# High-part products first in each chunk, a split first context tile, 28 warm-up pairs, and half of the last scaling with its store on ScalarE

**Trace summary.** The page is one execution under the profiler, slowest core; times in us unless marked ns, Lnnn a source line. Parts: engine busy times, 40 slices in busy tenths (PEclk is TensorE's granted clock), DMA queues, the critical chain, the costliest instruction groups (busy, mean ns, idle before and its releaser), DMA issues.

```text
span 448.3 us, 5146 instructions; the slowest of 8 cores (447.1 to 448.3 us)
## 1 busy us (share of the span) xinstructions
PE 435.6 (97%) x2012; PEld 317.4 (71%) x2012; DVE 333.9 (74%) x326; ACT 269.7 (60%) x314; POOL 33.6 (7%) x33
## 2 busy tenths in 40 slices
PE   9999999899999999999899999999999999999993
PEld 9777887577677766667677576686777777777773
DVE  2651672997699599889774656579987987987974
ACT  3540444878968984696226434257777777777750
POOL 0000000000000001000043253600000000000000
PEclk9999999999999999999999999999999999999997
DMA  7999504999999999899708172696999999999201
GB/s 226 287 346 332 205 1 159 293 340 335 339 354 334 341 336 338 273 317 344 281 1 280 45 238 105 201 327 238 338 341 330 335 352 347 347 348 318 106 1 37
DMA packets 19368, 116.74 MB, mean 260 GB/s; under 512 B 3412, under 2 KB 3740, under 8 KB 5904
## 3 DMA queue, kind: packets, MB, share of 16 engines
q1 hardware_dynamic: 19344, 116.41, 76.9%
HBM read 116.00 MB, written 0.41 MB: 260 GB/s over the span
## 4 chain that ended last, share of the span: by engine, by line
PE 85%; DVE 8%; ACT 3%; POOL 1%; issue 1%; POOLq 0%; DVEq 0%; ACTq 0%
PE PS L334 20%; PE PS L336 20%; PE PS L335 20%; PE PS L1171 4%; DVE LO L315 3%; PE PS L1403 3%; PE PS L1432 3%; PE PS L597 2%; PE PS L572 2%; POOL TOTAL L501 1%; PE PS L1379 1%; PE PS L1386 1%; PE PS L1387 1%; PE PS L1388 1%; ACT HI L308 1%
## 5 line engine op out<-in xcount | busy, mean ns | idle before, releaser
L315 DVE TENSOR_TENSOR LO<-RAW,HI 128x2048 fp32r<-128x2048 f32 x83 | 187.3, 2284 | 16.7 <-ACT HI L308 16.7
L308 ACT ACTIVATE HI<-RAW 128x2048 fp32r<-128x2048 f32 x83 | 158.4, 1916 | 51.2 <-PE PS L336 41.7
L334 PE MATMUL PS<-HI,XH 128*100 128x512 f32 x264 | 105.5, 400 | 3.1 <-DVE LO L315 3.1
L335 PE MATMUL PS<-HI,XL 128*100 128x512 f32 x264 | 103.7, 393 | 0.0
L336 PE MATMUL PS<-LO,XH 128*100 128x512 f32 x228 | 89.9, 394 | 0.0
L334 PEld LDWEIGHTS PS<-HI,XH 128*100 128x100 f32 x264 | 43.4, 164 | 21.3 <-issue 3.0
L335 PEld LDWEIGHTS PS<-HI,XL 128*100 128x100 f32 x264 | 43.5, 165 | 16.6 <-issue 0.2
L336 PEld LDWEIGHTS PS<-LO,XH 128*100 128x100 f32 x228 | 37.4, 164 | 15.4
L315 DVE TENSOR_TENSOR MORE_LO<-MORE_RAW,HI 128x2048 fp32r<-128x2048 f32 x16 | 37.4, 2339 | 2.0 <-ACT HI L308 2.0
L308 ACT ACTIVATE HI<-MORE_RAW 128x2048 fp32r<-128x2048 f32 x16 | 30.8, 1925 | 10.4 <-PE PS L336 10.4
L812 ACT ACTIVATE E<-PS 128x400 f32<-128x400 f32 (+2 forms) x28 | 14.1, 503 | 30.1 <-PE PS L1388 30.1
(11 more groups left out here) (162 smaller groups left out, 612.3 us busy)
## 6 DMA issues: line engine op xcount, KB each, us to landing
RAW<-weights_dram SPq DMA_DIRECT2D x89, 1024.0 KB, 9.9
MORE_RAW<-weights_dram SPq DMA_DIRECT2D x16, 1024.0 KB, 9.2
CR<-context_dram SPq DMA_DIRECT2D x8, 361.0 KB, 10.6
RAW<-weights_dram SPq DMA_DIRECT2D x4, 256.0 KB, 7.8
XT<-x_t_dram SPq DMA_DIRECT2D x1, 400.0 KB, 16.1
R<-x_dram SPq DMA_DIRECT2D x1, 400.0 KB
out_dram<-R SPq DMA_DIRECT2D x2, 200.0 KB
CX<-context_dram SPq DMA_DIRECT2D x1, 328.0 KB, 16.9
```

The source lines that it names most:

```text
L308: act.activation(c.HI[:, hi_slot(chunk), :], raw, ACT.Copy).then_inc(c.w_hi, 1)
L315: dve.tensor_tensor(low, raw, c.HI[:, hi_slot(chunk), :].bitcast(F32), ALU.subtract).then_inc(c.w_lo, 1)
L334: pe.matmul(out, xh, wh, start=first, stop=False, skip_group_check=True)
L335: pe.matmul(out, xl, wh, start=False, stop=False, skip_group_check=True)
```

**Timings so far.**

| what | value |
|---|---|
| time, median of 3 runs | 450.38 us (450.26 to 450.56) |
| profiled execution: time / span of its slowest core | 450.2 us / 448.3 us |
| TensorE matmul (PE) busy | 435.6 us, 97% of the span |
| VectorE (DVE) busy | 333.9 us, 74% |
| ScalarE (ACT) busy | 269.7 us, 60% |
| chain that ended last, by engine | PE 85%, DVE 8%, ACT 3% |
| DMA | 116.74 MB, mean 260 GB/s |

**Computes.**

```python
x = layernorm(x + retention(x, Wq, Wk, Wv, Wg, Wo, g_norm_weight))   # 8 heads, keys 128, values 256
x = layernorm(x + attention(x, ctx, wq, wk, wv, wo, wk_ctx, wv_ctx)) # 16 heads, 4 kv heads; the keys
                                                                     # are the 722 of ctx and the 100 of x
x = layernorm(x + (silu(x @ w_gate.T) * (x @ w_up.T)) @ w_down.T)    # hidden 4096
return x
```

**Modification.** In `chunk_product` without `between`, the products of all four blocks with the high weights run first, after a wait for the high part alone, and the four products with the low weights run behind a wait for the low part. The number of products is the same. The first context tile is loaded and copied to its high part in two pieces, of 384 and 338 columns. The warm-up has 28 pairs in place of 32. In the last layernorm VectorE computes a bias (minus mean times inverse root), scales the first half as before, and ScalarE scales the second half with that bias and issues its store itself. The diff, without the declarations of the new tile and semaphores:

```diff
@@ -49,7 +49,8 @@
 NEG = -1e30
 LATE = 256
 WARM_BANK = 3
-WARM_START, WARM_LN = 32, (17, 13)
+EARLY = 3 * P
+WARM_START, WARM_LN = 28, (17, 13)
 
 
 C_CTX = 0
...
@@ -349,10 +353,24 @@
 
 def chunk_product(c, pe, chunk, bank, xh, xl, first, last, between=None):
 
+    if between is not None:
+        for k in range(CK):
+            block_product(c, pe, chunk, k, bank, xh, xl, first, last)
+            between(k)
+        return
+
+
+    out = c.PS[0:T, bank, :]
+    wait_hi(c, pe, chunk)
     for k in range(CK):
-        block_product(c, pe, chunk, k, bank, xh, xl, first, last)
-        if between is not None:
-            between(k)
+        wh = weight(c, chunk, k)[0]
+        pe.matmul(out, xh(k), wh, start=first and k == 0, stop=False, skip_group_check=True)
+        pe.matmul(out, xl(k), wh, start=False, stop=False, skip_group_check=True)
+    wait_lo(c, pe, chunk)
+    for k in range(CK):
+        mm = pe.matmul(out, xh(k), weight(c, chunk, k)[1], start=False,
+                       stop=last and k == CK - 1, skip_group_check=True)
+    mm.then_inc(c.chunk_used, 1)
 
 
 def variance(c, dve, name, sums, scale, eps, rows, n):
@@ -439,7 +457,11 @@
         if k < CK:
             cols = slice(k * W, (k + 1) * W)
             sp.dma_start(c.RAW[:, 0, cols], c.weights[0, :, cols]).then_inc(c.first_in[k], 16)
-            sp.dma_start(c.CR[:, k, :], c.context[k]).then_inc(c.ctx_in[k], 16)
+            if k == 0:
+                sp.dma_start(c.CR[:, 0, 0:EARLY], c.context[0, :, 0:EARLY]).then_inc(c.half_in, 16)
+                sp.dma_start(c.CR[:, 0, EARLY:], c.context[0, :, EARLY:]).then_inc(c.ctx_in[0], 16)
+            else:
+                sp.dma_start(c.CR[:, k, :], c.context[k]).then_inc(c.ctx_in[k], 16)
         if k == CK - 1:
             load(1)
         if k >= CK:
@@ -469,10 +491,8 @@
     sp.dma_start(c.MASK[:], c.ahead).then_inc(c.mask_in, 16)
     for chunk in range(C_LATE + RAW_N, C_END):
         load(chunk)
-    for n in range(2):
-        sp.wait_ge(c.normed, 3 * 2 + n + 1)
-        sp.dma_start(c.out[:, n * W:(n + 1) * W],
-                     c.R[:, n * W:(n + 1) * W]).then_inc(c.out_stored, 16)
+    sp.wait_ge(c.normed, 3 * 2 + 1)
+    sp.dma_start(c.out[:, 0:W], c.R[:, 0:W]).then_inc(c.out_stored, 16)
     sp.wait_ge(c.out_stored, 32)
 
 
@@ -539,7 +559,12 @@
     dve.wait_ge(c.mv_done, i + 1)
     variance(c, dve, f"ln{i}", c.MV[:, 1:2], 1.0, 1e-5, T, 1)
     refine(c, dve, f"ln{i}", T, 1)
-    for lo, hi in ((lo * P, hi * P) for _, lo, hi in LN_TURN) if i < 2 else ((0, W), (W, D)):
+    if i == 2:
+        dve.wait_ge(c.newton, sum(newton_steps(x) for x in ROOTS))
+        dve.scalar_tensor_tensor(out=c.BIAS[:], in0=c.MV[:, 0:1], scalar=-1.0,
+                                 in1=c.ROOT[0:T, root_cols("ln2", 1)], op0=ALU.mult,
+                                 op1=ALU.mult).then_inc(c.bias_made, 1)
+    for lo, hi in ((lo * P, hi * P) for _, lo, hi in LN_TURN) if i < 2 else ((0, W),):
         r = c.R[:, lo:hi]
         dve.tensor_scalar(r, r, c.MV[:, 0:1], c.ROOT[0:T, root_cols(f"ln{i}", 1)], ALU.subtract,
                           ALU.mult).then_inc(c.normed, 1)
@@ -640,8 +665,12 @@
             act.activation(c.HI[:, 0, cols], c.RAW[:, 0, cols], ACT.Copy).then_inc(c.w_hi, 1)
         if k == CK:
             split_hi(c, act, 1)
+        if k == 0:
+            act.wait_ge(c.half_in, 16)
+            act.activation(c.CH[:, 0, 0:EARLY], c.CR[:, 0, 0:EARLY], ACT.Copy).then_inc(c.ctx_hi, 1)
+        at = slice(EARLY if k == 0 else 0, CTX)
         act.wait_ge(c.ctx_in[k], 16)
-        act.activation(c.CH[:, k, :], c.CR[:, k, :], ACT.Copy).then_inc(c.ctx_hi, 1)
+        act.activation(c.CH[:, k, at], c.CR[:, k, at], ACT.Copy).then_inc(c.ctx_hi, 1)
     split_hi(c, act, 2)
     split_hi(c, act, 3)
 
@@ -874,7 +903,12 @@
                 act.wait_ge(c.hid_turned, t + 1)
                 act.activation(c.HH[:, t % 2, :], c.PS[:, 6 + t % 2, 0:GT],
                                ACT.Copy).then_inc(c.hid_hi, 1)
-    layernorm_scalar(c, act, 2)
+    root(c, act, "ln2", T, 1)
+    act.wait_ge(c.bias_made, 1)
+    act.activation(c.R[:, W:D], c.R[:, W:D], ACT.Identity, bias=c.BIAS[:, 0:1],
+                   scale=c.ROOT[0:T, root_cols("ln2", 1)]).then_inc(c.late_normed, 1)
+    act.wait_ge(c.late_normed, 1)
+    act.dma_start(c.out[:, W:D], c.R[:, W:D]).then_inc(c.out_stored, 16)
 
 
 def rotate(dve, c, src, cos, sin, out1, out2):
@@ -900,7 +934,7 @@
                               c.HI[:, 0, cols].bitcast(F32), ALU.subtract).then_inc(c.w_lo, 1)
         if k == CK:
             vector_lo(c, dve, 1)
-        dve.wait_ge(c.ctx_hi, k + 1)
+        dve.wait_ge(c.ctx_hi, k + 2)
         dve.tensor_tensor(c.CL[:, k, :], c.CR[:, k, :], c.CH[:, k, :].bitcast(F32),
                           ALU.subtract).then_inc(c.ctx_lo, 1)
     vector_lo(c, dve, 2)
@@ -1166,8 +1200,10 @@
 
             for n, (made, part, w) in enumerate(((c.ctx_hi, c.CH, wh), (c.ctx_lo, c.CL, wh),
                                                  (c.w_lo, c.CH, wl))):
-                pe.wait_ge(made, k + 1)
+                pe.wait_ge(made, k + 1 + (k > 0 and n == 0))
                 for m in range(CB):
+                    if k == n == 0 and m * P == EARLY:
+                        pe.wait_ge(c.ctx_hi, 2)
                     mm = pe.matmul(c.PS[0:ROWS[m], m, :], part[:, k, m * P:m * P + ROWS[m]], w,
                                    start=k == n == 0, stop=False, skip_group_check=True)
             if k == CK - 1:
```

More of the change, by code:

```diff
@@ L141, in allocate @@
     c.SS = sb("SS", [P, CB * KV_N])
+    c.BIAS = sb("BIAS", [T, 1])
     c.STATS, c.MV = sb("STATS", [T, D // LATE, 6]), sb("MV", [T, 2])
@@ L188, in semaphores @@
         sem("xt_in"), sem("x_in"), sem("tables_in"), sem("mask_in"), sem("late_in"))
+    c.bias_made, c.late_normed = sem("bias_made"), sem("late_normed")
     c.out_stored, c.made, c.x_hi, c.x_lo = sem("out_stored"), sem("made"), sem("x_hi"), sem("x_lo")
@@ L225, in semaphores @@
     c.raw_in = [sem(f"raw_in{i}") for i in range(RAW_N + MORE_N)]
+    c.half_in = sem("half_in")
     c.first_in = [sem(f"first_in{k}") for k in range(CK)]
```

**Predicted.** TensorE, busy 97% of the span, was taken to bound the kernel. Order 2.6, warm-up 0.8 and tail 0.2 us sum to 3.6 us, less a little coming back, giving 446.9 us, range 445.8 to 448.8.

**After the run.** Run time went down by 1.0%.

The changed kernel takes 445.98 us (median of 4 runs, 445.65 to 446.08), against 450.42 us for the kernel before in the same comparison: 4.44 us less, a ratio of 0.990 with a 95% interval of 0.9888 to 0.9913. Its profiled execution took 445.65 us, with a span of 443.8 us on its slowest core. Two executions in the experiments, one of the new order alone (487.37 us) and one with the first tile in one piece (479.10 us), ran with cores of one die at a lower granted clock (0.86 to 0.95 instead of 0.99 and more), and the medians and ranges given leave them out.

The account below looks back on a forecast made before the run.

Parts of the forecast that it names:

- a little that was to come back: In the attention, new waits for VectorE were to return a little of the 3.6 us gain; no size given.
- The mechanism: In a chunk, eight high-weight products take about 1.9 us, above the longest low-part wait of 1.5 us, so waits vanish.
- The term for the order: In chunk products without interleaved work, TensorE's low-part waits vanish: 2.6 us counted of 3.1 us in four waits.
- The warm-up's term: At the start, eight dropped warm-up products at 0.09 to 0.1 us each let the first context product begin 0.8 us earlier.
- The split of the first tile: At the first context product, half the high tile is ready before 9.31 us; starting at 10.05 needs nothing late.
- The tail: In the last layernorm, the bias costs about 0.2 us but the second scaling runs beside the first: 0.2 us gained, perhaps none.
- the strongest way to no gain: In the retention panels, TensorE runs into transfers or VectorE, the 2.6 us returns, the tail loses 0.5 us: about 450.1 us.
- The prediction's premise: Throughout the kernel, ScalarE's waits for a weight chunk end with TensorE giving buffers back, not with a transfer.

**Why the prediction was right, and where its terms were off.**

The prediction was 446.9 us, in a range of 445.8 to 448.8, faster with a chance of 0.92. The kernel took 445.98 us, so the direction was right, and the time lies near the low end of the range. The forecast gain was 3.6 us, made of 2.6 us from the order of the products, 0.8 us from the shorter warm-up and 0.2 us from the tail, less a little that was to come back. The measured gain is 4.4 us.

**The main cause is the order of the products.** With the high-part products first, TensorE no longer stands still at four chunks whose low part VectorE hadn't finished, and those four waits were worth 3.7 to 3.8 us of the 4.4 gained. The new order put alone into the old kernel took 446.39 us against 450.39, and the stretch from the first context product to the last layernorm became 3.80 us shorter. The new order with the old wait ahead of each chunk took 449.82 us; all four waits were back, and that stretch was 0.14 us longer than in the old kernel. So it is the later need for the low part that gains, and the sequence of the products by itself gives nothing.

**The mechanism was as forecast.** The prediction said that eight high products last 1.9 us, longer than the longest wait, so that each wait would vanish and not just shrink. In the new kernel's table of TensorE's waits the low part has no line left.

**The term for the order was sized too small, twice.** The prediction read 3.1 us from the table of waits and took 0.5 us off, in case one of the four waits lay in a form of product that the change doesn't touch. All four lay in the form that it touches. And the table itself says too little: in the kernel before, from the start of the last matmul ahead of a wait to the start of the next, the four gaps were 1.86, 0.82, 0.85 and 1.12 us, 4.65 us in all, where four usual distances of 0.23 us make 0.93. That is 3.7 us lost, while the table adds up idle time from the drawn end of the matmul ahead, about 0.16 us too late each time. The Trainium skill, "Perfetto Trace Analysis", section "Tensor Engine Instruction (MATMUL, LD_WEIGHTS)", says that TensorE's ends in a profile are estimated from the size of the instruction and not observed. The traces here agree: matmuls drawn 0.39 to 0.40 us long start every 0.23 us.

**The warm-up's term came out, but its size is less sure than the two profiles make it.** The prediction took 0.8 us for the eight dropped products, at 0.09 to 0.1 us each. It read that pace from counts by stretch, which count a product in every stretch that it touches; from start to start the late products are 0.11 us apart, 0.9 us for eight. The first context product of the median core begins 0.87 us earlier, at 9.06 against 9.93 us, but these are single executions, and in other runs it began at 9.35 to 9.61 us with 28 pairs and at 10.36 with 32. Two comparisons of kernel times give an estimate. With the old wait put back into the changed kernel, the time was 0.57 us below that of the kernel before, though by its profile it lost 0.14 us in the stages and 0.19 in the tail, which leaves 0.9 us for the start. The new order put alone into the old kernel took 0.41 us more than the whole change, though it was 0.11 us shorter in the stages and 0.21 in the tail, which leaves 0.7. The split of the first tile was rightly given no price of its own: with the tile in one piece the kernel took 446.08 us, no more than the slowest run of the kernel after. On three of eight cores TensorE then waited 0.2 to 0.5 us for the tile, but not on the core that ended last.

**The tail came out with the other sign.** The prediction had the second scaling run beside the first and gain 0.2 us. It runs beside it, but takes 0.81 us on ScalarE where VectorE took 0.54. It begins when the bias is there, 0.46 us after the start of the last step of the root. On VectorE it began 0.66 us after that step, behind the first scaling, so it now begins 0.20 us earlier and ends 0.07 us later. ScalarE then takes 0.55 to 0.59 us to issue the store, where SyncE took 0.31 to 0.34, and on core 4 the last piece of the result lands 0.16 us later in this stretch. The bias also moves the first scaling back by 0.15 us. With the old tail put back the stretch after the last addition of rows was 7.13 us, against 7.30 with the new one: a loss of 0.17 us.

**Nothing came back.** The prediction took a little off for new waits in the attention, and named transfers or VectorE as the strongest way to no gain. TensorE's two waits for VectorE in the attention are 0.6 and 0.6 us in both kernels. Transfers did come closer: ScalarE's waits for a whole weight chunk from DMA were 6 to 9 us on a core before, in three waits, and 11 to 15 us after, in five or six. The prediction's premise that such waits end with TensorE giving buffers back, and not with a transfer, thus had three exceptions even before. TensorE's table has no wait for ScalarE's high part in either kernel, so this delayed nothing that TensorE waited for.

The sum by what was measured: 0.87 for the warm-up, 3.7 for the order, less 0.19 in the tail, is 4.4 us, the measured gain. That it fits so closely is partly luck, as the first term could have come out some tenths of a us smaller or larger in other executions.

**What to carry to other kernels.**

If an operand is made in two parts on two engines, let the consumer wait for each part where it is first used, and put the work that needs only the early part in front. That hides a late second part for as long as this work lasts: here 1.9 us, for parts that held TensorE up by 0.6 to 1.6 us. Price such a wait by the distance between the starts of the matmuls on its two sides, less the usual one. Moving half of a last step to a parallel engine took nothing off the path here, as that engine needed another input made first and was slower both at the step and at issuing its store.

**What the runs showed of the hardware that was not expected.**

The pace of TensorE's first products rises at a moment that differs from core to core, and with it the end of a warm-up of fixed length. In the kernel after, core 1 (x is the number of warm-up instructions in a stretch, the value after the engines is the granted clock):

```profile
4.00:6.00 2.00, 2.00 (x11) 2.00 (x11) 0.00 (x0) 0.23 (x1) 0.00 (x0) 1.00 0.83 210
6.00:7.00 1.00, 1.00 (x11) 1.00 (x10) 0.57 (x1) 0.40 (x1) 0.00 (x0) 1.00 0.91 284
```

and core 2 of the same execution:

```profile
4.00:6.00 2.00, 2.00 (x20) 2.00 (x20) 0.00 (x0) 0.30 (x1) 0.00 (x0) 1.00 0.78 247
6.00:7.00 1.00, 1.00 (x12) 1.00 (x11) 0.64 (x1) 1.00 (x3) 0.00 (x0) 1.00 1.15 337
```

Both began at 0.99 us with the same products. Between 4 and 6 us the rows count 11 of them on core 1 and 20 on core 2. On core 1 they start 0.21 us apart up to 6.06 us and 0.11 us apart from there; on core 2 this happens at 3.93 us. The first context product began at 9.68 us on core 1 and at 8.68 on core 2. The column of the granted clock shows 1.00, the level of 2.4 GHz, in all four rows, but the first clock record of the trace, at that level, begins only at 6.08 us on core 1 and at 3.99 on core 2, where the pace rises. Ahead of the first record the column's 1.00 rests on no record, and the pace tells more. On the 48 cores of the six traces the first record lies between 3.85 and 7.16 us, while the products always began at 0.99 to 1.00. As the kernel's time is that of its last core, a core whose pace rises late sets the end: in the profiled execution of the kernel before, the first context product began at 10.85 us on the slowest core and at 9.93 in the median one.
